# Moments on ScalarE, x prepared a stage ahead, split spreads and a third value bank in a conv-and-attention kernel

### What does this kernel compute?

```python
# x: (4, 256, 56, 56) f32; P = 32 paths of 4 channels
y = relu(bn(einsum('bchw,kc->bkhw', x, w1) + b1))          # 128 channels
y = relu(bn(conv3x3(y, w2, groups=32) + b2))
y = einsum('bphxy,pch->bpcxy', y.reshape(B, P, 4, H, W), w3) + b3
y = relu(bn_paths(y, g3, be3))                             # 32 paths x 256 channels
x = bn(sum(y, axis=1) + x, g4, be4)                        # the fourth normalisation
q, k, v = Wq @ x, Wk @ x, Wv @ x                           # n = 3136 pixels a batch
energy = einsum('bon,bom->bnm', q, k)
out = einsum('bcm,bnm->bcn', v, softmax(energy, axis=-1))
return gamma * out + x
```

### What does the change do?

The statistics for the fourth normalisation are no longer made by `bn_stats` on VectorE; ScalarE makes the sum and the sum of squares of each half of a chunk, shifted by the mean of chunk 0, in four passes with an accumulator. The maximum and the inverse sum are split into f32r halves, and each is spread by two f32r products in place of one f32 product. The products with the values run four tiles behind the scores, not three; the maximum is turned after tile 24's scores and ahead of the last three tiles of products. The inverses are made at tile 5 of the next stage, spread at 8, scaled at 11, and the residual is added at 14 (before: end of the stage, 4, 8, 12). The first stage of a batch prepares two chunks of the next batch's x, the last one none. In the turn the values use three banks in place of two, one tile for each tile of scores.

```diff
+MOMENTS_AFTER = (3, 4, 5, 6)
...
-LAG = 3
-
-AT_SPREAD, AT_SCALE, AT_ADD, AT_RESIDUAL = 4, 8, 12, 20
+LAG = 4
+
+AT_INVERT, AT_SPREAD, AT_SCALE, AT_ADD, AT_RESIDUAL = 5, 8, 11, 14, 22
+AT_TURN = NMT + 1
 AT_NORM, AT_SPLIT = 6, 9
-AT_NORM_LAST, AT_SPLIT_LAST = 1, 3
+AT_NORM_TWO, AT_SPLIT_TWO = 16, 19
...
-V_LATE = 22
-V_STEP = [4 + 4 * i // 5 for i in range(V_LATE)]
-AT_SPREAD_ONLY, AT_SCALE_ONLY = 2, 5
+V_RING = 3
+V_STEPS = 21
+V_TURN = 22
+V_FIRST = 4
+AT_SPREAD_ONLY, AT_SCALE_ONLY = 1, 3
...
+    def prepared(b, j):
+
+        g = b * NCH + j
+        if isinstance(j, int):
+            return (g, g + 1) if j == 0 else (g + 1,) if j < NCH - 1 else ()
+        return (g + 1,)
+
+    def v_out(i):
+
+        return ps[0:MT[i], (BANK_O, BANK_O + 1, BANK_SUM)[i % V_RING], 0:CIN]
 
     def t_dst(t, u):
...
-                    if following:
-                        spill_next((b + 1) * NCH + j)
+                    for n in prepared(b, j) if following else ():
+                        spill_next(NCH + n)
+                        if j == 0:
+                            load_next(NCH + n + 1)
                     if following and j == NCH - 1:
-                        for at in range(2, 4):
+                        sp.wait_ge(xn_spilled, 2 * 16 * (b + 1) * NCH)
+                        for at in range(2, 5):
                             load_keys(b + 1, at)
-                        sp.wait_ge(xn_spilled, 2 * 16 * (b + 1) * NCH)
-                        load_keys(b + 1, 4)
                     if j:
                         store_out(b, j - 1)
                         load_residual(b * NCH + j)
-                    if following:
-                        load_next((b + 1) * NCH + j + 1)
+                    if following and 0 < j < NCH - 1:
+                        load_next((b + 1) * NCH + j + 2)
                 if following:
                     for at in range(5, len(T_ORDER)):
                         load_keys(b + 1, at)
...
+            def moment(c, slot, step):
+
+                k, q = divmod(step, 2)
+                if step == 0:
+                    act.wait_ge(shift_ready, 1)
+                    act.wait_ge(dve_read, sums_after(c + 1, N_DVE - 1))
+                act.wait_ge(s_stats, 2 * HALVES * (SUMS + c) + step)
+                A(dull[:, :], sums[slot][:, k], ACT.Square if q else ACT.Identity,
+                  bias=c1("shift4", 2)[:, k:k + 1], accum_out=stats_of(k, c)[:, q:q + 1])\
+                    .then_inc(s_stats, 1)
...
+                    if k in MOMENTS_AFTER and (not isinstance(n, int) or n >= 3):
+                        moment(n - 3, (b - 3) % SUMS, MOMENTS_AFTER.index(k))
...
+            for c in range(NALL - 3, NALL):
+                for step in range(2 * HALVES):
+                    moment(c, c % SUMS, step)
+            root(3)
+            A(c1("sd4", 2), c1("var4", 2), ACT.Sqrt).then_inc(sd_ready, 1)
...
-                    if following and i == (AT_NORM if ahead else AT_NORM_LAST):
-                        act.wait_ge(xn_loaded, g * 16 + 16)
-                        normalise(xn, xn_normed)
+                    if following and i in (AT_NORM, AT_NORM_TWO):
+                        for n in prepared(b, j)[i == AT_NORM_TWO:][:1]:
+                            act.wait_ge(xn_loaded, n * 16 + 16)
+                            normalise(xn, xn_normed)
...
-            def chunk_stats(c, slot):
-
-                dve.wait_ge(dve_read, sums_after(c + 1, N_DVE - 1))
+            def shift_by_first():
+
+                dve.wait_ge(dve_read, sums_after(1, N_DVE - 1))
                 for k in range(HALVES):
-                    dve.bn_stats(stats_at(k, c), sums[slot][:, k]).then_inc(s_stats, 1)
+                    link(dve.bn_stats(stats_at(k, 0), sums[0][:, k]))
+                    link(dve.bn_aggr(mean_var[:, k], stats_at(k, 0)))
+                link(dve.tensor_scalar(c1("shift4", 2), mean_var[:, :, 0], -1.0, None, ALU.mult))
+                dve.sem_inc(shift_ready, 1)
...
-                    if d == STATS_AFTER and like >= 2:
-                        chunk_stats(r - 2, (like - 2) % SUMS)
-
-            row(0, 0)
...
-            chunk_stats(NALL - 1, (NALL - 1) % SUMS)
-            dve.wait_ge(s_stats, 2 * BATCH + NALL * HALVES)
-            for k in range(HALVES):
-                bn_coefs(k, stats[:, k].rearrange("p n s -> p (n s)"), c1("g4", 2)[:, k:k + 1],
-                         c1("be4", 2)[:, k:k + 1], c1("scale4", 2)[:, k:k + 1],
-                         c1("bias4", 2)[:, k:k + 1], c1(f"var4_{k}"), c1(f"sd4_{k}"), 3 + k,
-                         mean_var[:, k])
+            dve.wait_ge(s_stats, 2 * HALVES * (SUMS + NALL))
...
-            def spread(values, out):
+            def spread(values, half):
 
                 return dve.tensor_tensor(
-                    out[:, :, :],
+                    diag[:, half],
                     ident[0:QSUB, 0:QSUB].unsqueeze(1).to_broadcast([QSUB, 4, QSUB]),
                     values[:, :].unsqueeze(2).to_broadcast([QSUB, 4, QSUB]), ALU.mult)
...
-                dve.wait_ge(maxq_done, g + 1)
-                spread(max_q, diag).then_inc(diag_done, 1)
+                dve.wait_ge(maxq_done, 3 * g + 1)
+                copy(max_hi[:, :], max_q[:, :]).then_inc(maxq_done, 1)
+                dve.wait_ge(maxq_done, 3 * g + 2)
+                dve.tensor_tensor(max_lo[:, :], max_q[:, :], max_hi[:, :].bitcast(F32),
+                                  ALU.subtract).then_inc(maxq_done, 1)
+                spread(max_hi.bitcast(F32), 0).then_inc(diag_done, 1)
+                dve.wait_ge(maxq_done, 3 * g + 3)
+                spread(max_lo, 1).then_inc(diag_done, 1)
...
-                dve.wait_ge(inv_step, 2 * g + 2)
-                spread(inv_q, inv_diag).then_inc(inv_diag_done, 1)
+                dve.wait_ge(inv_step, 4 * g + 2)
+                copy(inv_hi[:, :], inv_q[:, :]).then_inc(inv_step, 1)
+                dve.wait_ge(inv_step, 4 * g + 3)
+                dve.tensor_tensor(inv_lo[:, :], inv_q[:, :], inv_hi[:, :].bitcast(F32),
+                                  ALU.subtract).then_inc(inv_step, 1)
+                spread(inv_hi.bitcast(F32), 0).then_inc(inv_diag_done, 1)
+                dve.wait_ge(inv_step, 4 * g + 4)
...
+                    if late and i == AT_INVERT:
+                        inverses(g - 1)
...
-                if i < 2:
+                if i == 0:
                     pe.wait_ge(o_evac, ONE + (b + 1) * NCH * HALVES)
-                else:
-                    pe.wait_ge(v_lo_done, NMT + NMT * b + i - 1)
+                elif i == 2:
+                    pe.wait_ge(o_scaled, (b + 1) * NCH * HALVES)
+                elif i >= V_RING:
...
-                pe.wait_ge(diag_done, g + 1)
-                mm(ps[:, BANK_MAX, 0:CHUNK], ones[0:QSUB, :],
-                   diag[:, :, :].rearrange("p a n -> p (a n)")).then_inc(maxb_done, 1)
+                for half in range(2):
+                    pe.wait_ge(diag_done, 2 * g + half + 1)
+                    ins = mm(ps[:, BANK_MAX, 0:CHUNK], ones_r[:, :],
+                             diag[:, half].rearrange("p a n -> p (a n)"),
+                             start=half == 0, stop=half == 1)
...
-                    if ahead and i == NMT + LAG - 1:
+                    if ahead and i == AT_TURN:
                         turn_max(g + 1)
+                    if not late and i == LAG:
+                        pe.wait_ge(v_lo_done, NMT + NMT * b)
...
                             spread_inverses(b * NCH - 1)
-                        for v in range(V_LATE):
-                            if V_STEP[v] == i:
-                                v_of(before, v)
+                        if i >= V_FIRST:
+                            v_of(before, i - V_FIRST)
+                if before is not None:
+                    for v in range(V_STEPS, V_TURN):
+                        v_of(before, v)
                 turn_max(b * NCH)
                 if before is not None:
-                    for v in range(V_LATE, NMT):
+                    for v in range(V_TURN, NMT):
                         v_of(before, v)
 
             def batch(b, following):
```

More of the change, by code:

```diff
@@ L220, in conv_attention_kernel @@
     sums, act_out = bufs[:SUMS], bufs[SUMS:]
+    dull = place("dull", [PART, CHUNK], at=l0_base + PATHS * CIN * 4 + 2 * BLOCKS * CHUNK * 4)
     x_again = [place(f"x_again{i}", [PART, HALVES, CHUNK], at=spare[i]) for i in range(2)]
@@ L249, in conv_attention_kernel @@
     o_buf = place("o_buf", [PART, HALVES, CHUNK])
-    diag = place("diag", [QSUB, 4, QSUB])
-    inv_diag = place("inv_diag", [QSUB, 4, QSUB])
+    diag = place("diag", [QSUB, 2, 4, QSUB], F32R)
+    ones_r = place("ones_r", [QSUB, PART], F32R)
     max_q = place("max_q", [QSUB, 4])
+    max_hi = place("max_hi", [QSUB, 4], F32R)
+    max_lo = place("max_lo", [QSUB, 4])
     inv_q = place("inv_q", [QSUB, 4])
+    inv_hi = place("inv_hi", [QSUB, 4], F32R)
+    inv_lo = place("inv_lo", [QSUB, 4])
     l1_end = cursor[0]
```

(138 more changed lines are left out.)

### Where does the old version spend its time?

The page is one execution under the profiler, slowest core; times in us unless marked ns, Lnnn a source line. Parts: engine busy times, 40 slices in busy tenths (PEclk is TensorE's granted clock), DMA queues, the critical chain, the costliest instruction groups (busy, mean ns, idle before and its releaser), DMA issues.

```text
span 3077.5 us, 46929 instructions
## 1 busy us (share of the span) xinstructions
PE 2793.8 (91%) x12817; PEld 2352.8 (76%) x12817; DVE 2301.4 (75%) x3435; ACT 1619.5 (53%) x2868; POOL 1461.8 (47%) x1000
## 2 busy tenths in 40 slices
PE   6996488888888699999989999998999998999997
PEld 3885355555555589889878999877998887899996
DVE  3317699999999667777847787775777785677777
ACT  4214243433432356666636666654666664566665
POOL 3000599999996024444513445441444443344455
PEclk9998688888887799999999999999999999999999
DMA  6000222222221401111331111132111124010000
GB/s 186 0 0 0 74 57 69 64 76 69 65 76 39 174 31 42 54 42 50 111 109 43 43 54 60 42 129 81 43 60 53 43 79 133 22 37 24 24 24 18
DMA packets 121003, 184.48 MB, mean 60 GB/s; under 512 B 22514, under 2 KB 110898, under 8 KB 120882
## 3 DMA queue, kind: packets, MB, share of 16 engines
q1 hardware_dynamic: 120914, 183.37, 18.9%
HBM read 111.57 MB, written 51.38 MB: 53 GB/s over the span
## 4 chain that ended last, share of the span: by engine, by line
PE 71%; DVE 12%; issue 11%; DMA 2%; ACT 2%; SPq 1%; DVEq 1%; POOL 1%; POOLq 0%; ACTq 0%
PE ps L1278 70%; DVE buf L1097 6%; DMA xq_lo<-lo_spill 1%; DVE p_lo L1161 1%; DVE p_f L1228 1%; DVE stats L1079 1%; ACT scores L863 1%; DVE row_max L1154 1%; DMA x_ring<-in_x 0%; PE ps L1501 0%; SPq L464 0%; DVEq L1086 0%; DVE v_lo L1213 0%; ACT y_raw L794 0%; DVE path_w L275 0%
## 5 line engine op out<-in xcount | busy, mean ns | idle before, releaser
L738 POOL TENSOR_TENSOR p_sum<-p_f,p_sum 128x448 f32<-128x448 f32 (+1 forms) x644 | 761.0, 1182 | 683.9 <-DVE p_lo L1161 681.6
L1278 PE MATMUL ps<-staged,path_w 98*128 98x448 f32 x1792 | 571.8, 464 | 127.2 <-DVE buf L1097 87.1
L1154 DVE TENSOR_TENSOR row_max<-ps,row_max 128x448 f32<-128x448 f32 (+1 forms) x644 | 399.4, 620 | 358.0 <-ACT scores L863 357.5
L1097 DVE SCALAR_TENSOR_TENSOR buf<-ps,buf 128x896 f32<-128x896 f32 x625 | 630.4, 1079 | 4.7 <-PE ps L1278 0.8
L1278 PEld LDWEIGHTS ps<-staged,path_w 98*128 98x128 f32 x1792 | 384.6, 236 | 314.2 <-DVE buf L1097 246.0
L890 ACT ACTIVATE p_hi<-p_f 128x448 fp32r<-128x448 f32 (+1 forms) x700 | 404.2, 577 | 338.9 <-PE ps L1278 333.9
L1161 DVE TENSOR_TENSOR p_lo<-p_f,p_hi 128x448 fp32r<-128x448 f32 (+1 forms) x700 | 540.5, 773 | 3.1 <-ACT p_hi L890 1.4
L1278 PE MATMUL ps<-p_hi,v_hi 128*128 128x448 f32 (+1 forms) x1400 | 523.3, 374 | 20.0 <-DVE p_lo L1161 19.5
L711 POOL TENSOR_TENSOR buf<-buf,buf 128x896 f32<-128x896 f32 x243 | 513.0, 2111 | 54.0 <-ACT buf L821 36.3
L1278 PE MATMUL ps<-xq_hi,t_hi 128*128 (+3 forms) x1400 | 528.2, 377 | 0.9 <-DVE v_lo L1126 0.9
L1278 PE MATMUL ps<-p_lo,v_hi 128*128 128x448 f32 (+1 forms) x1400 | 513.2, 367 | 0.0
(11 more groups left out here) (162 smaller groups left out, 2701.0 us busy)
## 6 DMA issues: line engine op xcount, KB each, us to landing
xq_hi<-hi_spill SPq DMA_DIRECT2D x43, 448.0 KB, 4.0
xq_lo<-lo_spill SPq DMA_DIRECT2D x43, 448.0 KB, 4.6
x_ring<-in_x SPq DMA_DIRECT2D x28, 448.0 KB, 4.3
staged<-y_hi SPq DMA_DIRECT2D x224, 56.0 KB, 1.9
x_again<-in_x SPq DMA_DIRECT2D x28, 448.0 KB, 3.5
s_spill<-buf SPq DMA_DIRECT2D x28, 448.0 KB, 3.2
x_res<-s_spill SPq DMA_DIRECT2D x28, 448.0 KB, 4.1
out<-o_buf SPq DMA_DIRECT2D x28, 448.0 KB, 2.9
```

The costliest lines, as they stand in the source:

```text
L738: pool.tensor_tensor(p_sum[0:m, :], p_f[0:m, i % FRING], (p_f[0:m, 0] if i == 1 else p_sum[0:m, :]), ALU.add)\
L1097: dve.scalar_tensor_tensor(acc, ps[:, s:s + 2, 0:CHUNK], 0.0, acc if i or like else x_again[0][:, :, :], ALU.max, ALU.add).then_inc(dve_re ...
L1154: dve.tensor_tensor(row_max[0:m, :], ps[0:m, i % SRING, 0:CHUNK], scores[0:m, 0] if i == 1 else row_max[0:m, :], ALU.max)\
L1278: return nc.tensor.matmul(out, lhsT, rhs, start=start, stop=stop)
```

### What were the times without the change?

| what | value |
|---|---|
| median of three runs | 3079.3 us |
| profiled execution, its time and its span | 3080.36 us, 3077.5 us |
| busy: TensorE, VectorE, ScalarE, GpSimd | 91%, 75%, 53%, 47% |
| 340 to 1030 us (path stage): PE, DVE, ACT, POOL busy; clock | 571.79, 662.56, 248.39, 569.05 of 690 us; 0.80 |
| 1812 to 1876 us (one whole attention stage): PE, DVE, ACT, POOL busy; clock | 63.97, 49.96, 41.93, 30.42 of 64 us; 1.00 |
| 2004 to 2050 us (turn, products and t): PE, DVE busy | 40.55, 41.28 of 46 us |
| 2050 to 2131 us (turn, then scores and v): PE, DVE busy | 67.89, 35.26 of 81 us |
| VectorE's own idle time ahead of its path accumulations | 4.7 us in all |

### What happened to the run time?

Run time stayed within half a per cent, down by 0.3%.

The changed kernel takes 3070.62 us (median of nine runs, 3065.59 to 3074.41), against 3079.12 us for nine runs of the kernel before: a ratio of 0.997 with a 95% interval of 0.996 to 0.998. It is 8.5 us faster, a tenth of what was forecast, and lies outside the range of 2962 to 3022 us.

The account below looks back on a forecast made before the run. VectorE was taken to pace the path stage and TensorE the attention, except at batch turns. From 3079.3 us, minus 28 (path), 27 (whole stages) and 27 (turns) gave 2997; predicted 2996 us, range 2962 to 3022.

Parts of the forecast that it names:

- Whole attention stages: 24 attention stages: two f32r spreads and an earlier turn of the maximum shorten TensorE's work, net about -27 us.
- save 0.7 us: Attention stages: two spreads, each as two f32r matmuls (0.41 us) instead of f32 (some 0.75 us), save 0.7 us.
- hides a gap of 0.44 us: Attention stages: turning the maximum ahead of three tiles of products hides a 0.44 us gap at each stage end.
- Path stage: Path stage: 56 statistics (31.9 us) leave VectorE for ScalarE, GpSimd stays just below the pace; net about -28 us.
- 2 us more were forecast: Path stage: the added shift of the sums costs some 2 us.
- Batch turns: Three batch turns: three banks and an even step let TensorE run through, about -9 us a turn, -27 us.
- The stage ahead: Stage before a turn: gains little; x spills leave the path, but the 6.24 us key load stays behind the residual's add.
- The rival: Path stage and turns: ScalarE's moments, GpSimd's pace and the later residual add give about 3090 us; slower by over 0.2%: 0.03.

### Why was the prediction wrong?

The prediction summed three parts, 28 us from the path stage, 27 us from the whole attention stages and 27 us from the batch turns, to 2997 us. The last held, the first came to a quarter of its size, and the second came out with the other sign.

**The main cause.** In the whole stages the change set the products four tiles behind the scores, but left three slots for the high halves of the probabilities. ScalarE writes the high half of tile i only when the products of tile i - 3 are done, and with a lag of four TensorE makes those behind the scores of tile i + 1. ScalarE works in order: exponential, evacuation of a score tile, high half. So at the end of a stage the last scores leave PSUM late, the last running maximum on VectorE follows, and TensorE stands still ahead of the transposes of the maximum: they start up to 1.76 us behind the start of the matmul ahead of them, where 0.2 us is usual, once in each of 24 stages. With a fourth slot for the high halves and the lag still at four the kernel took 3034.0 us, 36.6 us below the changed kernel's 3070.6; with three slots and the lag back at three it took 3043.2 us. With the residual passes, which stand in the same chain, done two tiles earlier it still took 3066.3 us, and with the transposes a tile later 3066.6. The 36.6 us are half of the 74 us by which the forecast missed. The forecast took the turning of the maximum ahead of three tiles of products for a saving, and never set the lag against the depth of the ring. A row that could have warned stood in the profile of the kernel before, where ScalarE waited 333.9 us for TensorE ahead of the high halves:

```profile
L890 ACT ACTIVATE p_hi<-p_f 128x448 fp32r<-128x448 f32 (+1 forms) x700 | 404.2, 577 | 338.9 <-PE ps L1278 333.9
```

**Whole attention stages: "save 0.7 us" by the spreads, and a turned maximum that "hides a gap of 0.44 us". Wrong in sign.** The stages went from 64.06 to 65.04 us. Besides the pause, the 0.44 us was misread: it is not idle time but the four transposes themselves, a short piece that stands between two long rows of TensorE in the chain of the kernel before, and they are there after the change too:

```profile
1875.84 0.44 PE ps L1501 x4
```

The saving by the spreads was right: from the start of a spread's first matmul to the start of the second matmul behind the spread it was 1.04 and 0.96 us before (maximum and inverses, medians), and 0.69 and 0.63 us with four slots, 0.68 us less in all. But with the pause removed a stage took 63.52 us, 0.54 below the kernel before, where 1.1 was forecast. Two short stops of the kernel before, 0.3 us together in the stage that starts at 1814.00, were gone as well, but TensorE's matmuls followed one another more slowly in most stages: some 193 of 299 came 0.205 to 0.208 us behind the last one, in place of some 80, and that costs some 0.5 us a stage. The changed kernel has this in 17 of its 20 whole stages. What sets it was not found.

**Path stage: "about -28 us". It gave 6.9 us.** The mechanism was right: VectorE set the pace, a chunk without statistics took 21.95 us in place of some 23.05, and neither ScalarE's four passes nor GpSimd became the pace. Costs were missing, the first above all. VectorE stood idle for 2.4 to 2.9 us at each of five jumps back of its loop. From the jump to the next instruction took 3.56 us at the first of them, against 0.35 us before, and packets of 8 KB ran on the instruction queue within it. With 32 empty instructions ahead of the loop, which only move its code, the idle times vanished and the kernel took 3058.3 us, 12.4 us less. The loop was no longer than before (266 recorded instructions a turn against 283), so its place decided. The Trainium skill says in "Runtime: NRT & Kernel Launch", section "Instruction fetch mechanics", that a jump whose target lies outside the window of loaded code has to fetch it again before the engine goes on. The trace agrees, with the packets between the jump and the next instruction. Even in the kernel whose code was moved the accumulations took 643.1 us against 661.6, a gain of 18.5 us and not 28. The 22 accumulations around the making of the chunk 0 mean, by which the sums are shifted, took 24.7 us in place of 22, where 2 us more were forecast. And VectorE waited 6.0 us for TensorE's products ahead of its accumulations, 0.8 us before:

```profile
L1145 DVE SCALAR_TENSOR_TENSOR buf<-ps,buf 128x896 f32<-128x896 f32 x625 | 631.4, 1080 | 9.9 <-PE ps L1355 6.0 <-DVE vec L1126 0.2
```

TensorE in its turn waited 2.3 us for ScalarE's reads there, 0.2 us before. No run took the sums off ScalarE again, so how much of this they cost is not shown.

**Batch turns: TensorE runs through with three banks, "about -9 us a turn". Right, at 10.0 us.** The turns took 113.4, 113.2 and 114.1 us, against 124.6, 124.7 and 121.6. TensorE runs through scores and values for 48.63 us, where it had stopped for 1.6 us every 36 matmuls. The stage ahead gained nothing: in the second turn the late key load was issued 38.7 us after the turn's first spread (2001.09 to 2039.76), and before the change after 35.4 us (2006.71 to 2042.15), since the residual's add ahead of it moved from tile 12 to 14. From where that load landed to the end of the turn it went from 83.0 to 69.2 us (2048.39 to 2131.38, and 2045.12 to 2114.30). So the part with the banks gave 13.8 us, more than forecast, and the part ahead of the load took some 3 us back. No run changed the banks alone.

**The rival.** The way to a slower kernel that was named, ScalarE's moments and GpSimd as the pace of the path stage, did not come: GpSimd's adds took 2113 ns, 2111 before, and a turn got 10.0 us shorter. The two things that took most of the gain, the high halves' ring and the reloading of VectorE's code, were in no rival.

### What carries over to other kernels?

When one more tile of lag is put between a producer and a consumer, count the slots of every ring between them: with fewer slots than the lag, an in-order engine's write of a slot waits for work that now stands behind other work, and what follows it on that engine comes late too. Here that cost 36.6 us. A short row between two long ones of the same engine in the chain can be work and not a gap; look at what it is before it is counted as a saving. And where a loop's body runs to some hundred instructions an engine, compare the instruction queue's packets and the idle time behind the jumps before and after, since moving code alone can cost 12 us.

### What did the runs show of the hardware that was not expected?

VectorE's code was loaded again at each of the five jumps back of a loop of 266 recorded instructions, and at none of one of 283: 74 packets on the instruction queue against 43, and 49 after a shift by 32 instructions.

In part of the stages TensorE's f32r matmuls of 448 columns followed one another more slowly, all six kinds alike. Here is such a stretch after the change, at the full granted clock of 1.00 (2.4 GHz):

```profile
1780.18 0.37 PE L1351 MATMUL ps<-p_hi,v_hi 128*128 128x448 f32 x1
1780.39 0.37 PE L1351 MATMUL ps<-p_lo,v_hi 128*128 128x448 f32 x1
1780.59 0.37 PE L1351 MATMUL ps<-p_hi,v_lo 128*128 128x448 f32 x1
1780.80 0.37 PE L1351 MATMUL ps<-xq_hi,t_hi 128*128 x1
1781.01 0.37 PE L1351 MATMUL ps<-xq_lo,t_hi 128*128 x1
1781.21 0.37 PE L1351 MATMUL ps<-xq_hi,t_lo 128*128 x1
```

From the first to the last of these are 1.03 us, 0.206 us a matmul; in the kernel before the usual distance in a stage was 0.203 us. The same stage of the changed kernel has stretches of both. Of its 20 whole stages 17 had some 193 slow steps (0.205 to 0.208 us) and took 65.13 to 65.15 us, and three had 77 to 79 and took 64.46 to 64.49 us. It stayed in the run with four slots, so the pause is not its cause. Nor is it the lag of four alone: with the transposes a tile later and still a lag of four, 12 of 20 had 77 to 84, and at a lag of three 16 of 20 had 77 to 96. What it is stays open.
